# LSTM and GRU by sweeps: 16-bit input products in LSTM sweep 0, the exact ones spread over later steps, zero matmuls in the exact sweeps

### Which function is being tuned?

```python
xz = x @ Wx + b                       # LSTM, 512 tokens, state 128
for t in range(512):
    i, f, o = sigmoid(z[:, :3*D]); g = tanh(z[:, 3*D:])   # z = xz[t] + h @ Wh
    c = f * c + i * g
    h = o * tanh(c)
x = x + layernorm(banded_attention(hs))      # span 32, no softmax
h = gru(cond, x)                             # 512 tokens, state 128
x = x + mixture_of_8_experts(h)              # top 2
```

### What does the change do?

Sweep 0 takes 16-bit copies of Wx and x (made by ScalarE and VectorE once the load lands) and no bias. The bias goes in at sweep 1. The exact f32 product minus the 16-bit one is added one gate of one chunk per step, over steps 3 to 18 (`exact_x`). The preparation on VectorE is cut into smaller pieces and moved: the Wh parts over steps 1 to 5, the biases to steps 21 to 25, the seven pieces for the GRU and `x_lnb` from steps 19 to 25 into attention. The products of the initial state and the conditioning products are spread over steps of sweeps 5 and 4. Each step of the exact sweeps gets two matmuls of zeros, 384 columns each, on an unused part of PSUM (`FILL`). The load of `rest` waits for Wh, not for x.

```diff
+FILL = 2
...
+        wx16 = sb("wx16", [128, 4 * D], BF16)
+        x16 = sb("x16", [128, T], F16)
+        x16_neg = sb("x16_neg", [128, T], F16)
...
-            sp.wait_ge(x_in, 16)
+            sp.wait_ge(wh_in, 16)
             load(rest[:, :], t_in["rest"], rest_in)
...
+            act.wait_ge(first_in, 16)
+            act.activation(wx16[:, 0:2 * D], wx[:, 0:2 * D], ACT.Copy).then_inc(wx16_ready, 1)
             lstm(0, LSTM_SWEEPS * NCH, LSTM_ROUGH, lambda: take_qkv(0))
             attention(1)
...
+            dve.wait_ge(first_in, 16)
+            dve.tensor_copy(x16[:, 0:CH], xT[:, 0:CH]).then_inc(x16_ready, 1)
+            dve.tensor_copy(wx16[:, 2 * D:4 * D], wx[:, 2 * D:4 * D]).then_inc(wx16_ready, 1)
+            dve.wait_ge(x_in, 16)
+            dve.tensor_copy(x16[:, CH:T], xT[:, CH:T]).then_inc(x16_ready, 1)
+            dve.wait_ge(x16_ready, 2)
+            dve.tensor_scalar(x16_neg[:, :], x16[:, :], -1.0, None, ALU.mult).then_inc(x16_neg_ready, 1)
             dve.wait_ge(small_in, 16)
             split_bias(dve, link, bias, bias_rest, bias_parts)
             dve.drain().then_inc(lstm_bias_ready, 1)
...
-            PREPARE = {1: wh_rounded, 2: wh_left, 3: wh_second, 5: wh_third, 6: sums_for_means, 7: means, 8: centred,
-                       14: all_biases, 15: bias_step(0), 16: bias_step(1), 17: bias_step(2), 18: bias_step(3),
-                       19: gu_first, 20: gu_negative, 21: gu_left, 22: gu_second, 23: gu_third, 24: u_negative,
-                       25: x_and_lnb}
-            def attention():
+            PREPARE = {1: wh_rounded, 2: wh_left, 3: wh_second, 4: wh_third(0), 5: wh_third(1), 7: value_sum, 8: bias_sum,
+                       10: means, 12: centred, 21: all_biases, 22: bias_step(0), 23: bias_step(1), 24: bias_step(2),
+                       25: bias_step(3)}
...
+                for step in beside[0]:
+                    step()
                 masked(0)
                 masked(1)
+                for step in beside[1]:
+                    step()
                 variance(0)
                 masked(2)
                 masked(3)
                 scale(1)
                 variance(1)
+                dve.wait_ge(prep_step, X_LNB)
                 add_x(0)
...
+            def first_token(g):
+                mm(l_pre(0, g)[:, 0:1], wh[:, g * D:(g + 1) * D], cond)
+            def gate_biases(j, start=False):
                 for g in range(4):
-                    mm(l_pre(0, g)[:, 0:1], wh[:, g * D:(g + 1) * D], cond)
+                    mm(l_pre(j, g), bias_parts[:, :], pick_gate[:, g, :], start=(start and g == 0))
+            def exact_x(s):
+                g, j = divmod(s, NCH)
+                at, tokens = slice(g * D, (g + 1) * D), slice(j * CH, (j + 1) * CH)
+                if s == 0:
+                    pe.wait_ge(x16_neg_ready, 1)
+                pe.wait_ge(l_g_ready, s + 1)
+                pe.wait_ge(l_ifo_ready, s + 1)
+                mm(l_pre(j, g), wx[:, at], xT[:, tokens])
+                mm(l_pre(j, g), wx16[:, at], x16_neg[:, tokens])
             def lstm(k0, n, rough=0):
                 for s in range(n):
                     k, j = k0 + s // NCH, s % NCH
                     lo = j * CH
+                    if rough and 0 <= s - 3 < 4 * NCH:
+                        exact_x(s - 3)
                     if k == 0:
-                        if rough and s == 1:
-                            pe.wait_ge(x_in, 16)
-                        for g in range(4):
-                            mm(l_pre(j, g), wx[:, g * D:(g + 1) * D], xT[:, lo:lo + CH], start=(g == 0))
-                        if s == 0 and not rough:
-                            first_token()
-                        pe.wait_ge(lstm_bias_ready, 1)
-                        for g in range(4):
-                            ins = mm(l_pre(j, g), bias_parts[:, :], pick_gate[:, g, :])
-                        ins.then_inc(l_pre_ready, 1)
+                        if rough:
+                            if j < 2:
+                                pe.wait_ge(x16_ready, j + 1)
+                            if j == 0:
+                                pe.wait_ge(wx16_ready, 2)
+                            for g in range(4):
+                                ins = mm(l_pre(j, g), wx16[:, g * D:(g + 1) * D], x16[:, lo:lo + CH], start=(g == 0))
+                            ins.then_inc(l_pre_ready, 1)
+                        else:
+                            gate_biases(j, start=True)
+                            if s == 0:
+                                for g in range(4):
+                                    first_token(g)
+                            for g in range(4):
+                                ins = mm(l_pre(j, g), wx[:, g * D:(g + 1) * D], xT[:, lo:lo + CH])
+                            ins.then_inc(l_pre_ready, 1)
                     elif k <= rough:
-                        if s == NCH:
-                            pe.wait_ge(prep_step, WH_NEG)
-                            pe.wait_ge(l_g_ready, 1)
-                            pe.wait_ge(l_ifo_ready, 1)
-                            for g in range(4):
-                                mm(l_pre(0, g)[:, 0:1], wh_parts[:, 0, g * D:(g + 1) * D], cond16[:, :])
-                        if s == 2 * NCH:
-                            pe.wait_ge(wh_in, 16)
-                            pe.wait_ge(small_in, 16)
-                            pe.wait_ge(l_g_ready, NCH + 1)
-                            pe.wait_ge(l_ifo_ready, NCH + 1)
-                            first_token()
-                            for g in range(4):
+                        if k == 1:
+                            pe.wait_ge(l_g_ready, s + 1 - NCH)
+                            pe.wait_ge(l_ifo_ready, s + 1 - NCH)
+                            if j == 0:
+                                pe.wait_ge(lstm_bias_ready, 1)
+                            gate_biases(j)
+                            if j == 0:
+                                pe.wait_ge(prep_step, WH_NEG)
+                                for g in range(4):
+                                    mm(l_pre(0, g)[:, 0:1], wh_parts[:, 0, g * D:(g + 1) * D], cond16[:, :])
+                        if k == 4 and j:
+                            if j == 1:
+                                pe.wait_ge(consts_ready, 1)
+                                pe.wait_ge(cond_rows_ready, 1)
+                                pe.wait_ge(rest_in, 16)
+                            ins = mm(cond_rows_pre, cond_rows[:, j - 1, :], gc[:, (j - 1) * D:j * D], start=(j == 1))
+                            if j == NCH - 1:
+                                ins.then_inc(cond_rows_sum, 1)
+                        if k == 5 and j >= 2:
+                            pe.wait_ge(l_g_ready, 5 * NCH + 1)
+                            pe.wait_ge(l_ifo_ready, 5 * NCH + 1)
+                            for g in (2 * j - 4, 2 * j - 3):
+                                first_token(g)
                                 mm(l_pre(0, g)[:, 0:1], wh_neg[:, g * D:(g + 1) * D], cond16[:, :])
-                        if s == 3 * NCH:
-                            pe.wait_ge(consts_ready, 1)
-                            pe.wait_ge(cond_rows_ready, 1)
-                            pe.wait_ge(rest_in, 16)
-                            for g in range(3):
-                                ins = mm(cond_rows_pre, cond_rows[:, g, :], gc[:, g * D:(g + 1) * D], start=(g == 0))
...
-                        mm(l_guess(j), ident16[:, :], d[:, lo + 1:lo + 1 + CH], start=(k == 1)).then_inc(l_guess_ready, 1)
+                        ins = mm(l_guess(j), ident16[:, :], d[:, lo + 1:lo + 1 + CH], start=(k == 1))
+                        for _ in range(FILL if rough else 0):
+                            ins = mm(ps[:, G_BANK + j, CH:512], warm_rhs[:, 0:128], warm_rhs[:, CH:512])
+                        ins.then_inc(l_guess_ready, 1)
...
-                pe.wait_ge(prep_step, X_LNB)
+                pe.wait_ge(prep_step, BIAS_SPLIT)
...
+                        if j == 0 and k in (1, rough):
+                            pe.wait_ge(prep_step, GU_NEG if k == 1 else U_NEG)
                         pe.wait_ge(g_h_ready, s + 1 - NCH)
```

More of the change, by code:

```diff
@@ L214, in recurrent_kernel @@
         logits, gates_T_pre, gates_bias, x2_rows = ps[:, 5, 3 * D:3 * D + NE], ps[0:NE, 6, D:2 * D], ps[:, 6, 3 * D:4 * D], ps[:, 7, 0:D]
+        wx16_ready, x16_ready, x16_neg_ready = sem("wx16_ready"), sem("x16_ready"), sem("x16_neg_ready")
         first_in, x_in, wh_in, small_in = sem("first_in"), sem("x_in"), sem("wh_in"), sem("small_in")
@@ L313, in general_path @@
                     stages()
-        WH_PART0, WH_NEG, WH_REST, WH_PART1, WH_PART2 = 1, 3, 4, 5, 6
-        V_SUM, BIAS_SUM, V_MEAN, BIAS_MEAN, WV, BIAS_ALL = 7, 8, 9, 10, 11, 12
-        BIAS_SPLIT, GU_PART0, GU_NEG, GU_REST, GU_PART1, GU_PART2, U_NEG, X_LNB = 16, 17, 18, 19, 20, 21, 22, 23
+        WH_PART0, WH_NEG, WH_REST, WH_PART1, WH_PART2 = 1, 3, 5, 6, 8
```

(59 more changed lines are left out.)

### What did one profiled run look like?

The page is one execution under the profiler, slowest core; times in us unless marked ns, Lnnn a source line. Parts: engine busy times, 40 slices in busy tenths (PEclk is TensorE's granted clock), DMA queues, the critical chain, the costliest instruction groups (busy, mean ns, idle before and its releaser), DMA issues.

```text
span 146.1 us, 3463 instructions; the slowest of 8 cores (144.0 to 146.1 us)
## 1 busy us (share of the span) xinstructions
PE 117.5 (80%) x1048; PEld 90.5 (62%) x1048; DVE 124.4 (85%) x504; ACT 108.4 (74%) x447; POOL 9.5 (6%) x37
## 2 busy tenths in 40 slices
PE   5994997668466767999877988988888888999940
PEld 2793995457343436998654644766666676758930
DVE  1669888999999999884489999999999999998550
ACT  4058579978887876664599999999899998775610
POOL 7300000000000000001182000000000000000000
PEclk9999569999965555599998799999999999999997
DMA  4657910000000000000000000000000000000000
GB/s 117 153 183 222 313 47 2 0 4 0 2 0 4 0 0 0 2 4 0 2 0 0 4 2 0 0 7 0 2 0 4 0 0 2 0 7 0 0 15 20
DMA packets 2472, 4.10 MB, mean 28 GB/s; under 512 B 136, under 2 KB 1552, under 8 KB 2448
## 3 DMA queue, kind: packets, MB, share of 16 engines
q1 hardware_dynamic: 2304, 3.74, 8.9%
q10 hardware_dynamic: 144, 0.08, 0.3%
HBM read 3.76 MB, written 0.07 MB: 26 GB/s over the span
## 4 chain that ended last, share of the span: by engine, by line
PE 43%; DVE 30%; issue 12%; ACT 9%; DVEq 1%; POOL 0%; POOLq 0%
PE ps L916 43%; DVE g_new L749 8%; DVE l_d L578 4%; DVE g_d L769 3%; DVE g_rough L759 3%; ACT g_rz L493 2%; DVE g_rh L740 2%; DVE l_h L566 2%; DVE l_ig L571 2%; ACT g_rz L491 2%; DVE l_c L591 2%; ACT g_cand L486 2%; ACT g_keep L494 2%; DVE l_rough L563 2%; DVE g_h L759 1%
## 5 line engine op out<-in xcount | busy, mean ns | idle before, releaser
L442 ACT ACTIVATE l_g<-ps 128x128 f32<-128x128 f32 (+1 forms) x52 | 14.5, 279 | 17.0 <-PE ps L916 15.0
L449 ACT ACTIVATE l_ifo<-ps 128x384 f32<-128x384 f32 (+1 forms) x52 | 25.1, 482 | 0.0
L491 ACT ACTIVATE g_rz<-ps 128x128 f32<-128x128 f32 (+1 forms) x64 | 17.9, 280 | 4.1 <-PE ps L916 2.1
L916 PE MATMUL ps<-l_d,wh_parts 128*128 128x128 bf16 x96 | 13.4, 288 | 8.3 <-DVE l_d L578 8.3
L591 DVE TENSOR_TENSOR_SCAN l_c<-l_ifo,l_c,l_ig 128x128 f32<-128x128 f32 (+1 forms) x39 | 18.7, 480 | 0.7
L486 ACT ACTIVATE g_cand<-ps 128x128 f32<-128x128 f32 (+1 forms) x64 | 18.4, 287 | 0.7 <-PE ps L916 0.5
L494 ACT ACTIVATE g_keep<-ps 128x128 f32<-128x128 f32 (+1 forms) x64 | 18.2, 285 | 0.0
L493 ACT ACTIVATE g_rz<-ps 128x128 f32<-128x128 f32 (+1 forms) x64 | 17.7, 276 | 0.2 <-PE ps L916 0.2
L916 PE MATMUL ps<-l_rough,wh_parts 128*128 128x128 f16 x128 | 12.3, 233 | 5.3 <-DVE l_rough L563 5.2
L749 DVE TENSOR_TENSOR g_new<-g_rz,g_cand 128x128 f32<-128x128 f32 (+1 forms) x64 | 15.8, 247 | 0.8 <-ACT g_cand L486 0.4
L447 ACT ACTIVATE l_tc<-l_c 128x128 f32<-128x128 f32 (+1 forms) x52 | 15.8, 305 | 0.4 <-DVE l_c L591 0.4
(11 more groups left out here) (173 smaller groups left out, 280.6 us busy)
## 6 DMA issues: line engine op xcount, KB each, us to landing
w<-in_W SPq DMA_DIRECT2D x1, 1024.0 KB
rest<-in_rest SPq DMA_DIRECT2D x1, 768.0 KB, 5.5
wx_x<-in_wx_x SPq DMA_DIRECT2D x1, 320.0 KB, 3.7
wh<-in_Wh SPq DMA_DIRECT2D x1, 256.0 KB, 2.8
wx_x<-in_wx_x SPq DMA_DIRECT2D x1, 192.0 KB, 3.8
small<-in_small ACTq DMA_DIRECT2D x1, 79.5 KB, 3.9
out<-sums SPq DMA_DIRECT2D x1, 64.0 KB, 1.6
w<-in_W SPq DMA_DIRECT2D x1, 0.5 KB
```

The costliest lines, as they stand in the source:

```text
L442: act.activation(cell[:, j, :], l_pre(j, 3), ACT.Tanh).then_inc(l_g_ready, 1)
L449: act.activation(ifo[:, j, :, :].rearrange("p g t -> p (g t)"), l_pre(j, 0, 3), ACT.Sigmoid).then_inc(l_ifo_ready, 1)
L491: act.activation(rz[:, j, 0, :], g_pre(j, 0), ACT.Sigmoid).then_inc(g_r_ready, 1)
L916: return pe.matmul(out_, lhsT, rhs, start=start, stop=True, skip_group_check=True)
```

### What were the times without the change?

| | us |
|---|---|
| median of 3 runs | 149.08 (148.16 to 150.2) |
| the profiled execution, its own time | 148.23 |
| its span on the slowest core (core 5); all cores 144.0 to 146.1 | 146.1 |
| TensorE busy, matmuls | 117.5 (80%) |
| VectorE busy | 124.4 (85%) |
| ScalarE busy | 108.4 (74%) |
| mean granted TensorE clock, by core | 0.885 to 0.896 |

### Did it help?

New time over old: 0.958, so faster.

The changed kernel takes 142.53 us (median of 4 runs, 142.29 to 143.1) against 148.62 us before (median of 4 runs, 147.99 to 150.2): ratio 0.958, 95% interval 0.9495 to 0.9665. The profiled execution took 143.1 us, its longest span is 141.3 us (core 7).

The account below looks back on a forecast made before the run. VectorE was taken to bound the LSTM, waiting in rough sweeps only when TensorE is late; the last exact sweep was TensorE-bound. Front 0.8, exact steps 1.2 and last sweep 1.1 sum to 3.1 us, so 146.0 us, range 143.5 to 148.4.

Parts of the forecast that it names:

- The direction: Whole kernel: faster, 146.0 us; chance 0.50 of faster by over 2%, 0.41 within 2%, 0.09 slower by over 2%.
- the part on the zero matmuls: Exact LSTM sweeps: two 384-column matmuls a step hold the high clock; 1.2 us over fifteen steps, about 1.1 in the last sweep.
- the front of the LSTM: Rough sweeps: lighter sweep 0 removes early idle time, casts take most of the head start; 0.8 us gained, between 0 and 2.
- costs about what it relieves: VectorE preparation moved into attention: its cost there about equals the relief in rough sweeps 5 and 6.
- eleven matmuls at the low clock: Sixteen later front steps gain three matmul records each; at 0.115 us apiece in the slow stretch, eleven make 1.27 us a step.
- VectorE's 1.12: Rough sweeps before the change: VectorE's steps, preparation included, take 1.12 us each without the 1.0 us wait for TensorE.

### Why the forecast of 146.0 us was wrong in its size

The direction and the part on the zero matmuls were right; the front of the LSTM was mis-sized. The main causes of the measured 6.1 us are two. Zero matmuls in the exact sweeps keep TensorE's clock high, which is worth 2.3 us. And the front became 3.1 us shorter, mostly because two f32 products no longer stand in one piece each and because pieces of VectorE's preparation left the rough sweeps, for which the forecast had no gain.

**The zero matmuls: predicted 2.3 us, measured 2.3.** The forecast was that two 384-column matmuls of zeros in each exact step hold the high clock, worth 1.2 us over fifteen steps and 1.1 in the last sweep. With them taken out alone the kernel took 144.86 instead of 142.53 us, and the granted clock of the exact sweeps was 0.50 (1.2 GHz) instead of 1.00 (2.4 GHz). In the traces before and after, the stretches shrank by 1.2 and 1.05 us. The Trainium skill, "TensorE: Matmul & The Clock Gate", Part 1, says that the throttled state is the default and that activity releases it; the trace agrees, and zeros counted as activity here. The same part of that page of the Trainium skill gives a start-to-start spacing of 106.7 ns for matmuls of 128 columns at the low clock and 55.6 ns at the high one. In these traces four of them are spaced 0.43 us at the low clock (16.45 to 16.88 us before, 0.107 each) and 0.22 us at the high one (16.62 to 16.84 us after, 0.055 each).

**The front: predicted 0.8 us, measured 3.1** (from the start of step 0 to that of step 26 of the LSTM, 27.8 to 24.7 us; a step is one chunk of 128 tokens, four make a sweep). Three terms make it up. Each is the difference of two kernels' medians over the cores, from one profiled execution of each, and they add up in this order only:

- The f32 products of the first token and of the conditioning, spread over several steps: 1.3 us (27.8 to 26.5 when they are spread in the kernel before). The forecast had no term for it. They stood in one piece each in the slow stretch, 1.82 and 1.54 us of TensorE, and the steps behind them waited 1.74 and 1.03 us. Put back in one piece in the changed kernel, where only some cores have a short slow stretch, they cost 0.6 us of the stretch and 1.0 us of the time.
- The preparation moved from the rough sweeps into attention, and cut smaller: 1.7 us (26.5 to 24.8), 1.4 of it in steps 12 to 26. The step of the forecast that failed here is "costs about what it relieves". It relieves 1.4 us and costs 0.1 at most, because VectorE is the limit of the rough steps (0.76 us a step without a piece, 1.02 with one) and was idle for 1.8 us at one wait of attention. Both were readable in the trace before. No run moved the preparation alone: the two kernels compared also differ in the order of one load.
- The 16-bit sweep 0 with its exact products: 0.1 us (24.8 to 24.7), and 0.3 by which step 0 begins earlier than with the f32 sweep 0 put back (7.72 to 7.39), against 0.8 forecast. With the products left out altogether the stretch took 24.2: sweep 0 gains 0.6 in it, and the products added back cost 0.5.

The slowest core sets the time, and its spans give the same order. As medians over all executions of the longest span, spreading the products alone took 1.05 us off (146.2 to 145.15), the zero matmuls 2.35 (143.1 to 140.75), the 16-bit part 0.8 (141.55 to 140.75), and 1.25 is left for the preparation. In the measured times the share of the preparation is not resolved: from the kernel with the products spread alone to the one with the f32 sweep 0 put back is 2.7 us, of which the zero matmuls are 2.3, and these times have 95% intervals of 0.6 to 1.3 us on either side.

**The clock at the front.** The forecast that eleven matmuls at the low clock would make 1.27 us a step, more than VectorE's 1.12, came into play on two cores only. In the changed kernel six of eight cores had no low stretch there, and the other two a short one (0.61 and 0.65 from 10.8 to 14.2 us, 0.89 and 0.85 from 14.2 to 17.6). On these two, steps 0 to 12 took 12.4 and 12.5 us instead of 11.9; on the first of them all of that is one step of 1.23 us instead of 0.77, near the forecast's 1.27. Before the change the clock from 14.2 to 17.6 us was 0.50 to 0.66 on all eight. What TensorE did ahead of it differs: busy 1.4 to 1.6 of the 3.4 us from 10.8 to 14.2 us before, 2.8 to 3.4 after, on all cores. Filling that sparse stretch with zeros in the kernel before kept the clock at 1.00 on six cores. It is not the exact products that hold it, as without them it was high too. Which core loses the clock is not explained by this: the two cores that lost it after the change had TensorE busy 1.5 and 1.7 us from 8.1 to 11.5 us, and three that kept it 1.6 to 1.7.

What the low clock costs depends on what TensorE has to do in it. With the two f32 products in one piece each it cost 1.4 us: in the kernel before, steps 5 to 12 took 8.4 us at the low clock, and 7.0 where zeros in the sparse stretch kept it high. With the products spread and the f32 sweep 0 put back it cost nothing: the clock was low on all cores, and the same steps took 6.24 us, against 6.23 at the high clock. So the 1.3 us of the first term are the price of long products and a low clock together; either remedy takes most of it.

**What is left.** Step 0 begins 0.2 us earlier than before the change (7.62 to 7.39). From the store to the end of the span 0.4 us were lost (4.75 to 5.1), without a cause that was looked for. Some 0.4 us lie outside the spans (time less longest span: 1.7 to 2.4 us before, mostly about 2.2, and 1.7 to 1.8 after). With the f32 sweep 0 put back the kernel took 144.54 us, 2.0 more than with the change, but only 0.8 us of it is in the spans; what makes the other 1.2 was not settled. So in time the 16-bit part is worth 2.0 us, and the trace accounts for 0.8 at most.

### What carries over to other kernels?

Price every part of a change, also those that its title names last: here the spreading of two f32 products and the moving of small VectorE pieces took more off the spans (2.3 us) than the 16-bit product (0.8), though by time alone, with 1.2 us outside the spans not explained, that order is not shown. A piece of work costs its full length on the engine that limits a stage, and next to nothing at a wait of that engine in another; look for both places in the trace before calling a move even. And where a stage is VectorE-bound with a sparse TensorE at the low clock, cheap zero matmuls can return the high one, but the time gains only if they hold it on the slowest core: in the kernel before, zeros in one sparse stretch gave 146.7 to 146.9 us in four executions of ten, and 148.1 to 148.5 in the rest, against 148.59 without them.

### What did the runs show of the hardware?

- The same program showed different clocks on its eight cores: with the change, 1.00 on six cores and 0.85 and 0.89 on two from 14.2 to 17.6 us; before it, 0.50 to 0.95 from 17.6 to 21.0 us. Cores before the change took 12.8 to 14.8 us for steps 0 to 12, the longest where the clock was low longest. A reading of one core is not the kernel's.
- Time less longest span was 1.7 to 1.8 us for the changed kernel and 3.0 to 3.2 us in all four runs with the f32 sweep 0 put back, a kernel that differs only in the LSTM's first 19 steps. A difference of spans can miss over 1 us of the time.
- The loads land at different times on different cores: with the f32 sweep 0 put back, step 0 began between 7.51 and 8.49 us.
